# Moving a weight total behind half the output product, and its neighbours

## The chip, the cores and the metric

The kernel runs as the same program on 8 cores of one Trainium2 chip, two of the sixteen batches on each. The time is that of the slowest core in device microseconds; a run of the kernel is judged by the median of several.

## The reference

One layer of a model with three parts, each added to the running rows `x` (16 batches of 64 rows of 512). The second and third parts are where the tail of the kernel is:

```python
x = x + _L0_xattn_ref(_layernorm(x), ctx_1024, ctx_1024, mask, ...)   # 64 queries against 1601 keys
x = x + _L0_attn_ref(_layernorm(x), wq, bq, wk, bk, wv, bv, wo, bo, rot_cos, rot_sin)
x = x + _L0_ffn_ref(_layernorm(x), w_gate, w_up, w_down)

def _weight_quant(w):                    # one scale for a whole weight
    scale = 1.0 / jnp.clip(jnp.mean(jnp.abs(w)), 1e-05)
    return jnp.clip(jnp.round(w * scale), -1.0, 1.0) / scale
def _act_quant(x):                       # one scale for a row
    scale = 127.0 / jnp.clip(jnp.max(jnp.abs(x), axis=-1, keepdims=True), 1e-05)
    return jnp.clip(jnp.round(x * scale), -128.0, 127.0) / scale
gate = silu(_act_quant(x) @ _weight_quant(w_gate).T)
up = _act_quant(x) @ _weight_quant(w_up).T
down = _act_quant(gate * up) @ _weight_quant(w_down).T
```

So each of the three feed-forward weights (2048 by 512) is summed in magnitude over all its elements before any of it can be rounded to -1, 0 or 1.

## The kernel before

Each core holds its two batches as 128 rows. Nothing is scheduled by a planner: every engine runs its own instruction stream in program order, and streams meet at counting semaphores. For the long first part the common order is a list written by hand, `PHASES`, one for each batch and each half of the heads; every engine walks the same list and does its own share of each entry.

In that list a `fill` n is one 128x512 (at the end 128x322, at the start 128x256) block of keys or values: TensorE multiplies it in three products for each of four row chunks, into one of three banks, and one engine empties the bank, adding the bias. Which engine is set by `ON_VECTOR` (L73): numbers in it are emptied by VectorE, the others by ScalarE, in `empty` (L716 on ScalarE, L718 on VectorE). Fill n + 3 waits until fill n is emptied. `scores` are the products with the queries, taken by VectorE (L898); `exp` is ScalarE's exponential (L761) with VectorE's normalisation behind it (L907); `turn` is TensorE's transpose of the probabilities (L419), which ScalarE and VectorE copy out (`lay`, L735 to L740) before the next one may start. `up sum` q is ScalarE's sum of magnitudes of a quarter of the up weight (`act_sum`, L756), which also frees a transfer buffer. `round` and `ternary` turn weights into -1, 0 and 1: GpSimd multiplies a quarter by the scale (`pool_ternary`, L1209), ScalarE takes the rounding constant off again (`act_round`, L811), VectorE clips.

Behind the phases comes the tail, one function for each engine (`pe_tail`, `act_tail`, `dve_tail`). Its order around the change: the projections k, q and v of the second part; ScalarE scales the value row (L829), raises the exponential of the scores (L833), and copies the turned probabilities (L836); VectorE lays the values (`bias_values`, L699); TensorE multiplies probabilities and values (L585); VectorE divides by the row sums (L1126, L1128) into `o_sb`; TensorE turns it in two halves (L594), a copy brings it to `oT2` (L843), and the output product follows in two halves of 256 columns (L499). Then 22 warm products (`pe_warm`, L476, on ones, read by nobody), while VectorE adds the rows (L986), takes the moments and the root, and rounds the rows to `hq`, ScalarE doing half of h3 (L852); TensorE turns `hq` (L605), and the gate and up products follow (L614).

Beside that runs the down weight. ScalarE sums the magnitudes of its four quarters (`act_down_sum`, L802), three of them ahead of the value row and the fourth behind the turned probabilities. `pe_last_sum` (L492) adds the four columns of partial sums over all partitions, each column a product with ones; `dve_mean` (L1029, L1032) makes the scale of it, and GpSimd, waiting for `wscale_ready`, scales the four quarters one behind the other. In ScalarE's stream stand, in this order: `act_round(2, 0)`, `act_round(2, 1)`, the square root of the third normalisation (L771), `act_round(2, 2)`, its half of h3.

The transfers of the down weight's last two quarters, of `bias_o` and of `aw_o` are issued by the sync engine when the first part's last products are done.

Of the kernel before, what the change touches and what calls it, by code (L numbers as in the profile page):

```python
# [21 lines left out]
B_ALL, S, D = 16, 64, 512  # L22
B = B_ALL // CORES
# [5 lines left out]
KC = D // P  # L29
G = D // P  # L30
HG = G // 2
RH = D // (H * DK) * S // H
# [14 lines left out]
QUARTERS = FFN_W // FF  # L47
# [17 lines left out]
for _b in range(B):  # L65
    keys_of = [[("k", _b, j, HG * _half + i) for j in range(TILES) for i in range(HG)] for _half in range(2)]
    if _b == 0:
# [2 lines left out]
    FILLS += [("v", _b, max(j for j in range(TILES) if TILE_C0[j] <= c), c) for c in range(CH)]  # L70
AT = {f: n for n, f in enumerate(FILLS)}
PER_B = len(FILLS) // B
ON_VECTOR = {2, 3, 7, 10, 11, 23, 25, 26, 31, 33, 34, 36, 44, 46, 54, 55}  # L73
FILL_ENGINES = ["dve" if n in ON_VECTOR else "act" for n in range(len(FILLS))]
FILL_BANKS = 3
FB0 = 8 - FILL_BANKS
# [36 lines left out]
             ("outputs", 0), ("fill", 32), ("tile", 3), ("late", (0, 7)), ("fill", 33),  # L113
             ("late", (7, CH)), ("outputs", 1)],
    (1, 0): [("scores", 0), ("fill", 34), ("up sum", 0), ("fill", 35), ("scores", 1), ("up sum", 1), ("mean", 0), ("fill", 36),
             ("up sum", 2), ("scores", 2), ("fill", 37), ("fill", 38), ("scores", 3), ("exp", 0), ("fill", 39), ("exp", 1),
             ("up sum", 3), ("fill", 40), ("turn", 0), ("exp", 2), ("fill", 41), ("round", 0), ("turn", 1), ("exp", 3),
             ("fill", 42), ("turn", 2), ("round", 1), ("ternary", 0), ("fill", 43), ("turn", 3), ("round", 2), ("ternary", 1),
             ("fill", 44)],
# [26 lines left out]
def build(nc, x, ctx, mask, xw_q, xb_q, xw_k, xb_k, xw_v, xb_v, xw_o, xb_o, aw_q, ab_q, aw_k, ab_k, aw_v, ab_v,  # L146
          aw_o, ab_o, rot_c, rot_s, w_gate, w_up, w_down, out):
    with ExitStack() as whole:
# [323 lines left out]
        def pe_warm(pe, times, bank):  # L472

            halves = ones[:, :].bitcast(BF16)
            for n in range(times):
                pe.matmul(PS[:, bank, :].rearrange("p (a n) -> p a n", a=2), halves[:, 0:P],  # L476
                          halves.unsqueeze(1).to_broadcast([P, 2, 2 * P]), start=True, stop=True)
# [8 lines left out]

        def pe_last_sum(pe):

            pe.wait_ge(wpart_ready, 3 * QUARTERS)
            pe.wait_ge(shifted2, 1)  # L490
            for q in range(QUARTERS):
                mm = pe.matmul(total_at[2], ones[:, :], wpart[:, 2, q:q + 1], start=(q == 0), stop=(q == QUARTERS - 1))  # L492
            mm.then_inc(wsummed, 1)

        def pe_project(pe, bank, lhs, w, done, ready=None, cols=slice(0, D)):
            for k in range(KC):
# [26 lines left out]
        def pe_tail(pe):  # L523
# [55 lines left out]
            for half in range(2):  # L579
# [5 lines left out]
                            mm = pe.matmul(PS[S * i:S * i + S, PV_BANKS[half] + par, q % 4 * (DK + 1):(q % 4 + 1) * (DK + 1)],  # L585
                                           pT2[keys, q, S * i:S * i + S], v2[keys, i, q, :], start=True, stop=True)
                mm.then_inc(pv2_done, 1)
            pe_last_sum(pe)
            pe_warm(pe, 1, 7)
            for half in range(2):  # L590
                pe_warm(pe, 1, 7)
                pe.wait_ge(o2_ready, half + 1)
                for k in range(2 * half, 2 * half + 2):
                    mm = pe.transpose(PS[:, OT_BANKS[half], k % 2 * P:(k % 2 + 1) * P], o_sb[:, k * P:(k + 1) * P], ident[:, :])  # L594
                mm.then_inc(o2_turned, 1)
            pe.wait_ge(aw_loaded["o"], 16)
            for bank, cols in zip(O_BANKS, D_HALVES):
                pe_project(pe, bank, lambda k: oT2[:, k, :], aw["o"], z_done,
                           lambda k: pe.wait_ge(oT2_ready, B * (k * 2 // KC + 1)), cols)

            pe_warm(pe, 22, 6)
            for half in range(2):
# [193 lines left out]
        def act_down_sum(act, q):  # L796

            act.wait_ge(raw_loaded["down"][q], 16)
            if q >= 2:

                act.wait_ge(wpart_ready, 2 * QUARTERS + q - 1)
            act.activation(tern(2, q % 2), down_in[q][:, :], ACT.Abs,  # L802
                           accum_out=wpart[:, 2, q:q + 1]).then_inc(wpart_ready, 1)
# [15 lines left out]
        def act_tail(act):  # L819
# [2 lines left out]
            act_sqrt(act, 1)  # L822
            act_table(act, 0, ACT.Exp)
            act.wait_ge(pv_done, 2 * G)
            for q in range(QUARTERS - 1):
                act_down_sum(act, q)
            act.wait_ge(ln_step[1], 8)
            act.wait_ge(qkv_done["v2p"], 1)
# [5 lines left out]
            for half in range(2):  # L834
                act.wait_ge(turned2, half + 1)
                act.activation(pT2[:, 4 * half:4 * half + 4, :].rearrange("p q c -> p (q c)"), PS[:, TURNED_BANKS[half], :],  # L836
                               ACT.Copy).then_inc(pT2_ready, 1)
            act_down_sum(act, QUARTERS - 1)
            act_table(act, 3, ACT.Sqrt)
            for half in range(2):  # L840
                act.wait_ge(o2_turned, half + 1)
                for i in range(B):
                    act.activation(oT2[:, K_HALVES[half], :].rearrange("p k (h i r) -> p i k h r", i=B, r=RH)[:, i],  # L843
                                   PS[:, OT_BANKS[half], 0:D // 2].rearrange("p (k i h r) -> p i k h r", k=KC // 2, i=B,
                                                                             r=RH)[:, i],
                                   ACT.Copy).then_inc(oT2_ready, 1)
            act_round(act, 2, 0)
            act_round(act, 2, 1)
            act_sqrt(act, 2)
# [184 lines left out]
        def dve_total(dve, i):  # L1034
            dve.wait_ge(wpart_ready, QUARTERS * (i + 1))
            dve.tensor_reduce(wsum[:, i:i + 1], wpart[:, i, :], AX.X, ALU.add).then_inc(wsum_ready, 1)
# [21 lines left out]
        def dve_tail(dve):  # L1058
# [63 lines left out]
            for half in range(2):  # L1122
                sums = PS[:, PV_BANKS[half]:PV_BANKS[half] + 2, 0:4 * (DK + 1)].rearrange("p a (q d) -> p a q d", d=DK + 1)
                rl = rl2[:, 8 * half:8 * half + 8].rearrange("p (a q) -> p a q", a=2)
                dve.wait_ge(pv2_done, half + 1)
                dve.reciprocal(rl, sums[:, :, :, DK]).then_inc(rl2_ready, 1)  # L1126
                dve.wait_ge(rl2_ready, half + 1)
                dve.tensor_tensor(o_heads[:, :, 4 * half:4 * half + 4, :], sums[:, :, :, 0:DK],  # L1128
                                  rl.unsqueeze(3).to_broadcast([P, 2, 4, DK]), ALU.mult).then_inc(o2_ready, 1)
            dve_mean(dve, 2)  # L1130
            dve.wait_ge(o_added, 1)
            dve_moments(dve, 2, x_res[:, :], dve_add_half(dve, O_BANKS, z_done, z_added))
# [404 lines left out]
```

## Time and profile before

| what | before |
|---|---|
| median of 3 runs | 273.08 us (272.33 to 273.8) |
| profiled execution, its own time | 273.67 us |
| span of its slowest core (core 4) | 271.6 us |
| spans of the eight cores | 263.4 to 271.6 us |
| TensorE busy | 257.3 us, 95% |
| VectorE busy | 164.4 us, 61% |
| ScalarE busy | 151.1 us, 56% |
| GpSimd busy | 54.0 us, 20% |

The profile describes one execution, on its slowest core unless another is named. Times in rows are microseconds from the start of the core's span. A timeline row gives start, length, engine, line, operation, output and inputs, shape and count, and in brackets how long the engine sat idle ahead of it and what ended the wait. PEld is TensorE's loading of weights. A stretch row gives for each engine its busy time and the instructions that began, then TensorE's granted clock (1.00 is 2.4 GHz, 0.50 is 1.2 GHz), the share of the transfer engines and GB/s. A product of f32 operands stands as two instructions in the tail.

### The profile page before, as it was taken

Reading aid. Unit: us, or ns where it says so; the run is one execution under the profiler, and the core shown is the slowest. Engines: PE = TensorE matmul, PEld = TensorE weight load, DVE = VectorE, ACT = ScalarE, POOL = GpSimd, SP = SyncE. Lnnn points to the kernel's source line nnn. Section 1 sums busy time; section 2 is a strip of 40 time slices with the busy share of each in tenths; the row PEclk is TensorE's granted clock in tenths of the full one; section 3 lists DMA queues with packets and bytes.
Section 4 is the critical chain, followed back from the end, with each engine's and each line's share of the span. In section 5 each row is a group of like instructions: output and inputs, shape, how many; then the busy total and the mean of one; then the engine's idle time right before and its main releaser. Section 6 shows DMA issues by size and latency. Waiting matters only on the chain.

```text
span 271.6 us, 5870 instructions; the slowest of 8 cores (263.4 to 271.6 us)
## 1 busy us (share of the span) xinstructions
PE 257.3 (95%) x2489; PEld 196.8 (72%) x2489; DVE 164.4 (61%) x362; ACT 151.1 (56%) x188; POOL 54.0 (20%) x47
## 2 busy tenths in 40 slices
PE   8699999999999999999999999999999999699975
PEld 3598966688857787887777786588887778484444
DVE  0565477864346756445565567688794577428892
ACT  2566275778412557720359992498513727776561
POOL 1000110000000000000002602050696492455000
PEclk9979999999999999999999999999999999779999
DMA  7999995002004050201998404627928299400001
GB/s 173 238 289 256 345 310 199 2 2 78 0 11 146 0 157 8 91 5 19 299 306 308 154 2 154 205 106 233 331 101 311 88 284 320 166 4 0 0 0 41
DMA packets 10730, 39.01 MB, mean 144 GB/s; under 512 B 1744, under 2 KB 4048, under 8 KB 7248
## 3 DMA queue, kind: packets, MB, share of 16 engines
q1 hardware_dynamic: 10432, 38.37, 44.3%
q10 hardware_dynamic: 272, 0.26, 0.5%
q8 instruction: 20, 0.33, 0.5%
q14 instruction: 6, 0.05, 0.1%
HBM read 38.37 MB, written 0.26 MB: 142 GB/s over the span
## 4 chain that ended last, share of the span: by engine, by line
PE 62%; DMA 16%; DVE 6%; SPq 6%; ACT 6%; issue 2%; DVEq 0%; ACTq 0%
PE PS L351 14%; PE PS L352 12%; PE PS L356 12%; PE PS L419 7%; DMA mask_raw<-in_mask 6%; DMA down_in<-in_w_down 5%; DMA up_in<-in_w_up 5%; PE PS L443 5%; PE PS L404 4%; SPq L1218 3%; PE PS L614 2%; ACT prob L761 2%; PE PS L499 1%; SPq L1231 1%; PE PS L643 1%
## 5 line engine op out<-in xcount | busy, mean ns | idle before, releaser
L351 PE MATMUL PS<-c_hi,wk_hi 128*128 128x512 f32 (+2 forms) x128 | 46.1, 367 | 2.6 <-DVE wk_lo L874 1.8
L352 PE MATMUL PS<-c_hi,wk_lo 128*128 128x512 f32 (+2 forms) x128 | 44.0, 349 | 0.0
L351 PE MATMUL PS<-wv_hi,c_hi 128*128 128x512 f32 (+1 forms) x104 | 42.9, 413 | 0.0
L352 PE MATMUL PS<-wv_hi,c_lo 128*128 128x512 f32 (+1 forms) x104 | 41.2, 396 | 0.0
L898 DVE CUSTOM_DVE_ANT_0 prob<-PS,nmask,nmax 128x402 f32<-128x402 f32 x48 | 27.7, 633 | 11.0 <-PE PS L404 10.7
L356 PE MATMUL PS<-c_lo,wk_hi 128*128 128x512 f32 (+2 forms) x128 | 34.1, 348 | 0.0
L356 PE MATMUL PS<-wv_lo,c_hi 128*128 128x512 f32 (+1 forms) x104 | 32.6, 394 | 0.0
L351 PEld LDWEIGHTS PS<-c_hi,wk_hi 128*128 128x128 f32 x128 | 24.8, 194 | 10.6 <-issue 3.8
L1209 POOL TENSOR_SCALAR up_in<-up_in,wscale 128x2048 f32<-128x2048 f32 x3 | 6.2, 2068 | 111.6 <-DMA up_in<-in_w_gate 111.6
L677 ACT ACTIVATE v_sb<-PS 128x512 f32<-128x512 f32 (+1 forms) x20 | 12.0, 598 | 29.0 <-PE PS L356 28.7
L761 ACT ACTIVATE prob<-prob,nmax 128x1608 f32<-128x1608 f32 x16 | 26.2, 1635 | 1.8 <-DVE nmax L898 1.8
L352 PEld LDWEIGHTS PS<-c_hi,wk_lo 128*128 128x128 f32 x128 | 25.0, 195 | 2.2
L419 PE MATMUL PS<-ident,prob 128*128 128x128 f32 (+1 forms) x208 | 25.4, 273 | 1.1 <-DVE probT L740 0.7
L351 PEld LDWEIGHTS PS<-wv_hi,c_hi 128*128 128x128 f32 (+1 forms) x104 | 19.1, 184 | 9.3 <-ACT v_sb L677 3.1
L419 PEld LDWEIGHTS PS<-ident,prob 128*128 128x128 f32 (+1 forms) x208 | 22.9, 139 | 4.0 <-issue 1.8
L356 PEld LDWEIGHTS PS<-c_lo,wk_hi 128*128 128x128 f32 x128 | 22.9, 194 | 2.8
L874 DVE TENSOR_TENSOR c_lo<-c_raw,c_hi 128x1024 fp32r<-128x1024 f32 (+2 forms) x16 | 15.5, 989 | 12.5 <-ACT c_hi L746 12.4
L735 ACT ACTIVATE probT<-PS 128x1024 f32<-128x1024 f32 x16 | 16.5, 1029 | 11.7 <-PE PS L419 11.7
L356 PEld LDWEIGHTS PS<-wv_lo,c_hi 128*128 128x128 f32 (+1 forms) x104 | 19.1, 184 | 5.1
L352 PEld LDWEIGHTS PS<-wv_hi,c_lo 128*128 128x128 f32 (+1 forms) x104 | 19.2, 184 | 4.2
L907 DVE TENSOR_SCALAR prob<-prob,rinv 128x1608 f32<-128x1608 f32 x16 | 20.8, 1300 | 0.6
L716 ACT ACTIVATE kT<-PS,bk_col 128x512 f32<-128x512 f32 (+2 forms) x22 | 12.6, 585 | 11.2 <-PE PS L356 11.2
(201 smaller groups left out, 402.7 us busy)
## 6 DMA issues: line engine op xcount, KB each, us to landing
c_raw<-in_ctx SPq DMA_DIRECT2D x8, 512.0 KB, 8.1
gate_in<-in_w_gate SPq DMA_DIRECT2D x4, 1024.0 KB, 20.2
up_in<-in_w_up SPq DMA_DIRECT2D x4, 1024.0 KB, 9.6
down_in<-in_w_down SPq DMA_DIRECT2D x4, 1024.0 KB, 12.6
up_in<-in_w_gate SPq DMA_DIRECT2D x3, 1024.0 KB, 7.0
raw_first<-in_w_up SPq DMA_DIRECT2D x2, 1024.0 KB, 6.6
raw_keys<-in_w_up SPq DMA_DIRECT2D x2, 1024.0 KB, 8.4
c_raw<-in_ctx SPq DMA_DIRECT2D x4, 322.0 KB, 8.3
```

What stands on the lines that cost most here:

```text
L351: pe.matmul(psum, lh, rh, start=(half == 0 and i == 0), stop=False)
L352: pe.matmul(psum, ll, rh, start=False, stop=False)
L356: last = pe.matmul(psum, lh, rl, start=False, stop=(half == 1 and i == n - 1))
L419: mm = pe.transpose(PS[0:keys.stop - keys.start, c // 4, c % 4 * P:(c % 4 + 1) * P], prob[s][i][:, keys], ident[:, :])
L443: mm = pe.matmul(dst[DK * i:DK * i + DK, :], v_sb[0:m, c, head:head + DK], probT[s][i][0:m, c, h * S:(h + 1) * S], start=(c == 0 and not ( ...
L677: return eng.activation(dst, src, ACT.Copy)
L716: ins = eng.activation(dst, src, ACT.Identity, bias=bk_col[:, i:i + 1])
L735: ins = eng.activation(dst[:, 0:8, :].rearrange("p c n -> p (c n)"), PS[:, 0:2, :].rearrange("p j n -> p (j n)"), ACT.Copy)
L761: act.activation(prob[s][i][:, 0:S2W], prob[s][i][:, 0:S2W], ACT.Exp, scale=-1.0, bias=nmax[:, i, SB - 1:SB], accum_out=rsum[:, i:i + 1]). ...
L874: dve.tensor_tensor(lo, raw, hi.bitcast(F32), ALU.subtract).then_inc(ready, 1)
L898: dve.tensor_tensor_reduce(prob[s][i][:, keys], PS[:, i, 0:SW], nmask[:, keys], 1.0, nmax[:, i, n - 1:n] if n else BIG, ALU.add, ALU.min, ...
L907: dve.tensor_scalar(prob[s][i][:, 0:S2W], prob[s][i][:, 0:S2W], rinv[:, i:i + 1], None, ALU.mult).then_inc(prob_ready, 1)
```

## The change

Three fills of batch 1, the numbers 39, 41 and 43, are emptied by VectorE instead of ScalarE, and the third up sum stands behind fill 38 instead of ahead of the third scores. In the tail ScalarE sums the third and fourth quarter of the down weight behind the turned probabilities. The copies of the turned output to `oT2` go from ScalarE to VectorE, behind its two divisions. VectorE then adds the four partial sums of the down weight (`dve_total`, as for the other two weights), and TensorE's `pe_last_sum` is one product of that column with ones, placed between the two halves of the output product; three warm products ahead of the turn of `o_sb` are gone.

```diff
--- before.py
+++ after.py
@@ -70,7 +70,7 @@
     FILLS += [("v", _b, max(j for j in range(TILES) if TILE_C0[j] <= c), c) for c in range(CH)]
 AT = {f: n for n, f in enumerate(FILLS)}
 PER_B = len(FILLS) // B
-ON_VECTOR = {2, 3, 7, 10, 11, 23, 25, 26, 31, 33, 34, 36, 44, 46, 54, 55}
+ON_VECTOR = {2, 3, 7, 10, 11, 23, 25, 26, 31, 33, 34, 36, 39, 41, 43, 44, 46, 54, 55}
 FILL_ENGINES = ["dve" if n in ON_VECTOR else "act" for n in range(len(FILLS))]
 FILL_BANKS = 3
 FB0 = 8 - FILL_BANKS
@@ -113,7 +113,7 @@
              ("outputs", 0), ("fill", 32), ("tile", 3), ("late", (0, 7)), ("fill", 33),
              ("late", (7, CH)), ("outputs", 1)],
     (1, 0): [("scores", 0), ("fill", 34), ("up sum", 0), ("fill", 35), ("scores", 1), ("up sum", 1), ("mean", 0), ("fill", 36),
-             ("up sum", 2), ("scores", 2), ("fill", 37), ("fill", 38), ("scores", 3), ("exp", 0), ("fill", 39), ("exp", 1),
+             ("scores", 2), ("fill", 37), ("fill", 38), ("up sum", 2), ("scores", 3), ("exp", 0), ("fill", 39), ("exp", 1),
              ("up sum", 3), ("fill", 40), ("turn", 0), ("exp", 2), ("fill", 41), ("round", 0), ("turn", 1), ("exp", 3),
              ("fill", 42), ("turn", 2), ("round", 1), ("ternary", 0), ("fill", 43), ("turn", 3), ("round", 2), ("ternary", 1),
              ("fill", 44)],
@@ -486,11 +486,8 @@
 
         def pe_last_sum(pe):
 
-            pe.wait_ge(wpart_ready, 3 * QUARTERS)
-            pe.wait_ge(shifted2, 1)
-            for q in range(QUARTERS):
-                mm = pe.matmul(total_at[2], ones[:, :], wpart[:, 2, q:q + 1], start=(q == 0), stop=(q == QUARTERS - 1))
-            mm.then_inc(wsummed, 1)
+            pe.wait_ge(wsum_ready, 3)
+            pe.matmul(total_at[2], ones[:, :], wsum[:, 2:3], start=True, stop=True).then_inc(wsummed, 1)
 
         def pe_project(pe, bank, lhs, w, done, ready=None, cols=slice(0, D)):
             for k in range(KC):
@@ -585,10 +582,7 @@
                             mm = pe.matmul(PS[S * i:S * i + S, PV_BANKS[half] + par, q % 4 * (DK + 1):(q % 4 + 1) * (DK + 1)],
                                            pT2[keys, q, S * i:S * i + S], v2[keys, i, q, :], start=True, stop=True)
                 mm.then_inc(pv2_done, 1)
-            pe_last_sum(pe)
-            pe_warm(pe, 1, 7)
             for half in range(2):
-                pe_warm(pe, 1, 7)
                 pe.wait_ge(o2_ready, half + 1)
                 for k in range(2 * half, 2 * half + 2):
                     mm = pe.transpose(PS[:, OT_BANKS[half], k % 2 * P:(k % 2 + 1) * P], o_sb[:, k * P:(k + 1) * P], ident[:, :])
@@ -597,6 +591,8 @@
             for bank, cols in zip(O_BANKS, D_HALVES):
                 pe_project(pe, bank, lambda k: oT2[:, k, :], aw["o"], z_done,
                            lambda k: pe.wait_ge(oT2_ready, B * (k * 2 // KC + 1)), cols)
+                if bank == O_BANKS[0]:
+                    pe_last_sum(pe)
 
             pe_warm(pe, 22, 6)
             for half in range(2):
@@ -822,7 +818,7 @@
             act_sqrt(act, 1)
             act_table(act, 0, ACT.Exp)
             act.wait_ge(pv_done, 2 * G)
-            for q in range(QUARTERS - 1):
+            for q in range(QUARTERS - 2):
                 act_down_sum(act, q)
             act.wait_ge(ln_step[1], 8)
             act.wait_ge(qkv_done["v2p"], 1)
@@ -835,15 +831,9 @@
                 act.wait_ge(turned2, half + 1)
                 act.activation(pT2[:, 4 * half:4 * half + 4, :].rearrange("p q c -> p (q c)"), PS[:, TURNED_BANKS[half], :],
                                ACT.Copy).then_inc(pT2_ready, 1)
-            act_down_sum(act, QUARTERS - 1)
+            for q in range(QUARTERS - 2, QUARTERS):
+                act_down_sum(act, q)
             act_table(act, 3, ACT.Sqrt)
-            for half in range(2):
-                act.wait_ge(o2_turned, half + 1)
-                for i in range(B):
-                    act.activation(oT2[:, K_HALVES[half], :].rearrange("p k (h i r) -> p i k h r", i=B, r=RH)[:, i],
-                                   PS[:, OT_BANKS[half], 0:D // 2].rearrange("p (k i h r) -> p i k h r", k=KC // 2, i=B,
-                                                                             r=RH)[:, i],
-                                   ACT.Copy).then_inc(oT2_ready, 1)
             act_round(act, 2, 0)
             act_round(act, 2, 1)
             act_sqrt(act, 2)
@@ -1127,6 +1117,13 @@
                 dve.wait_ge(rl2_ready, half + 1)
                 dve.tensor_tensor(o_heads[:, :, 4 * half:4 * half + 4, :], sums[:, :, :, 0:DK],
                                   rl.unsqueeze(3).to_broadcast([P, 2, 4, DK]), ALU.mult).then_inc(o2_ready, 1)
+            for half in range(2):
+                dve.wait_ge(o2_turned, half + 1)
+                for i in range(B):
+                    dve.tensor_copy(oT2[:, K_HALVES[half], :].rearrange("p k (h i r) -> p i k h r", i=B, r=RH)[:, i],
+                                    PS[:, OT_BANKS[half], 0:D // 2].rearrange("p (k i h r) -> p i k h r", k=KC // 2, i=B,
+                                                                              r=RH)[:, i]).then_inc(oT2_ready, 1)
+            dve_total(dve, 2)
             dve_mean(dve, 2)
             dve.wait_ge(o_added, 1)
             dve_moments(dve, 2, x_res[:, :], dve_add_half(dve, O_BANKS, z_done, z_added))
```

## Rows read from the trace of the kernel before

**Rows 1.** The list of cores, three of the eight.

```profile
core 4: 271.6 us, clock 0.981
...
core 6: 270.0 us, clock 0.992
core 7: 270.3 us, clock 0.981
```

**Rows 2.** The chain that ended last, core 4 (start us, length us, what).

```profile
215.70 14.15 DMA down_in<-in_w_down
...
252.45 6.23 PE PS L614 x28
```

**Rows 3.** Timeline of TensorE, core 4, first half of batch 1.

```profile
139.88 0.50 PE L351 MATMUL PS<-c_hi,wk_hi 128*128 128x512 f32 x1
...
159.24 1.61 PE L419 MATMUL PS<-ident,prob 128*128 128x128 f32 x13 [0.36 <-DVE probT L740]
160.61 0.39 PE L351 MATMUL PS<-c_hi,wk_hi 128*128 128x322 f32 x1
```

**Rows 4.** Timeline of core 4 in the tail.

```profile
229.23 1.20 PE L513 MATMUL PS<-aw_v_hi,hT_lo 128*128 128x512 f32 x4
...
229.88 1.91 ACT L802 ACTIVATE tern_down<-down_in 128x2048 bf16<-128x2048 f32 x1 [1.69 <-DMA down_in<-in_w_down]
...
233.03 1.12 PE L563 MATMUL PS<-ident,p 128*128 128x128 f32 x4 [1.57 <-ACT p L833]
...
239.10 0.42 DVE L1128 TENSOR_TENSOR o_sb<-PS,rl 128x256 f32<-128x256 f32 x1
...
250.44 0.51 ACT L852 ACTIVATE h<-h,qs 128x256 f32<-128x256 f32 x1 [1.10 <-DVE qs L1145]
```

**Rows 5.** Timeline of core 6 in the tail.

```profile
233.46 0.69 ACT L829 ACTIVATE v_row<-PS,root 128x512 f32<-128x512 f32 x1 [0.90 <-PE PS L513]
...
239.01 1.05 PE L492 MATMUL PS<-wpart,ones 128*128 128x1 f32 x8
...
239.49 0.42 DVE L1128 TENSOR_TENSOR o_sb<-PS,rl 128x256 f32<-128x256 f32 x1
...
240.62 8.02 POOL L1209 TENSOR_SCALAR down_in<-down_in,wscale 128x2048 f32<-128x2048 f32 x4 [3.09 <-DVE wscale L1032]
240.77 0.88 ACT L843 ACTIVATE oT<-PS 128x128 f32<-128x128 f32 x4 [0.48 <-PE PS L594]
...
241.36 3.69 PE L499 MATMUL PS<-aw_o,oT 128*128 128x256 f32 x16 [0.19 <-ACT oT L843]
...
244.88 4.91 PE L476 MATMUL PS<-ones 128*128 128x512 bf16 x22
...
246.55 1.90 ACT L811 ACTIVATE tern_down<-down_in 128x2048 bf16<-128x2048 f32 x1
...
247.62 1.02 DVE L1002 SCALAR_TENSOR_TENSOR root<-root,root,root 128x1 f32<-128x1 f32 x1
...
249.38 0.51 ACT L852 ACTIVATE h<-h,qs 128x256 f32<-128x256 f32 x1 [0.94 <-DVE qs L1145]
...
250.12 0.49 PE L605 MATMUL PS<-ident_b,hq 128*128 128x128 bf16 x4 [0.32 <-DVE hq L1152]
```

**Rows 6.** Stretches of 1 us, core 4 (columns named in the answer's head: clock behind POOL).

```profile
232.00:233.00 1.00, 0.00 (x0) 0.00 (x0) 0.51 (x1) 1.00 (x3) 0.08 (x1) 0.69 1.01 426
...
235.00:236.00 1.00, 1.00 (x32) 0.67 (x35) 0.00 (x0) 0.11 (x1) 0.88 (x1) 0.61 0.08 16
```

**Rows 7.** Timeline of VectorE and ScalarE, core 4, evacuation and third up sum.

```profile
124.73 0.75 DVE L718 TENSOR_SCALAR kT<-PS,bk_col 128x512 f32<-128x512 f32 x1 [1.77 <-PE PS L356]
...
140.56 1.92 ACT L756 ACTIVATE up_in<-up_in 128x2048 f32<-128x2048 f32 x1 [1.68 <-DMA up_in<-in_w_up]
```

**Rows 8.** Timeline of core 7 in the tail.

```profile
237.13 0.43 DVE L1128 TENSOR_TENSOR o_sb<-PS,rl 128x256 f32<-128x256 f32 x1
...
248.13 0.51 ACT L852 ACTIVATE h<-h,qs 128x256 f32<-128x256 f32 x1 [0.75 <-DVE qs L1145]
```

## Prediction

> **What bounds the kernel now.** I read the list of cores first, because the time is that of the slowest one. Core 4 sets it with 271.6 us, cores 7 and 6 are only 1.3 and 1.6 us behind [rows 1]; a gain that only core 4 has is worth 1.3 us at most. Then the chain that ended last: TensorE nearly throughout to 215.7 us, then 14.15 us of transfer of the down weights, then a tail of short steps from engine to engine [rows 2]. So I read two stretches instruction by instruction: the second batch's first half (139 to 163 us), where the diff moves work between ScalarE and VectorE, and the tail from 229 us, on cores 4, 6 and 7.
>
> In the first stretch the reader is to see TensorE stand still for ScalarE and VectorE. From the start of fill 39 at 139.88 to the start of fill 44 at 160.61 lie 20.7 us [rows 3]. The work in it is four fills of 512 columns (0.232 us a product, 2.8 us each), one of 322 (1.8 us) and four turns of 1.4 us, 18.6 us. So 2.1 us are waiting, for example the 0.36 us ahead of the turn at 159.24 [rows 3].
>
> In the tail three things are to be seen. On core 4 the third down sum waited 1.69 us for its transfer and ran from 229.88 to 231.79, while the value product it delays had ended at 230.43 [rows 4]; on core 6 the value row itself waited for TensorE, so the sum delays nothing there [rows 5]. Second, TensorE stood idle behind this on core 4, and its granted clock fell to half (1.2 GHz) from 232.4 to 235.8 [rows 6]. Third, the down weights: once the scale is known GpSimd scales four quarters, from 240.62 on core 6 and in 8.02 us, and ScalarE rounds three of them *ahead* of its half of the rounded rows h3 [rows 5]. Before, that chain ends at 248.45 and h3 starts at 249.38: 0.93 us of slack. This slack is what the change spends.
>
> **The change, part by part.**
>
> *Fills 39, 41 and 43 to VectorE, the third up sum two fills later.* ScalarE sheds three evacuations. It also empties fills 37 and 38 ahead of the up sum that waits for its transfer until 140.56 and takes 1.92 us, so the first exp starts at 142.5, when that sum ends. VectorE pays 0.75 us for an evacuation of 512 columns [rows 7], in places where it waits for ScalarE anyway; without that cover each would be paid on the path. I stepped the list of the phase through on core 4 with the durations of its rows: turn 1 no longer waits for anything but TensorE, turn 2 waits about 0.5 us for VectorE, whose normalisation runs into GpSimd's scaling, and turn 3 starts at 157.95 instead of 159.24. Gain: 1.3 us on core 4, by the same steps 1.6 on core 6 and 1.4 on core 7. Bounds: nothing, and all 2.1 us of waiting [rows 3]. TensorE is the chain from there to 215.7, and the transfers behind it are triggered by its fills, so I carry the gain through.
>
> *Third down sum behind the turned probabilities.* On core 4 the value row can start at 230.5 rather than 231.79, and exp, the turn that TensorE began at 233.03 [rows 4] and all behind it come 1.1 us earlier. Cores 6 and 7: nothing. The fourth sum then ends 1.9 us later, as it is queued behind the third (1.91 us [rows 4]). On core 6 it had ended before its products began at 239.01 [rows 5], so it now ends by 240.9, about when VectorE has finished its new copies (240.85, below) and well before the total is wanted at 242.35. That is its cover; each 0.1 us beyond it would be paid in the scale.
>
> *Eight sum products and three warm products out, the copies to VectorE.* On core 6 o_sb is complete at 239.91 [rows 5]. VectorE's copy of 128x128 out of PSUM is not in the trace; bounds are ScalarE's 0.22 us (0.88 for four [rows 5]) and half the 0.75 of a fill. I take 0.22, the same size and source. First pair done 240.4, the second 240.85, the output product starts at 240.5 instead of 241.36 and, with the total between its halves, ends at 244.45 instead of 245.05: 0.6 us gained at the last product. With the dearer copies it is 0.3.
>
> *The scale is now behind half the product.* Half of 3.69 us is 1.85: 242.35. The total as one product is two instructions of 0.13 (1.05 for eight [rows 5]): 242.6. From the end of the sum products to GpSimd's start are 0.56 us, as before: it starts at 243.15 instead of 240.62, 2.55 us later. Queued behind it: four GpSimd scalings, and on ScalarE, in order, two roundings, the square root of the last normalisation, a third rounding, then h3. The third rounding ended 7.83 us after GpSimd's start [rows 5], now 251.0. So h3 starts at 251.0 instead of 249.38, a loss of 1.6 us on core 6, although its own chain got 0.6 us earlier. That is one end.
>
> The other end is the Newton step L1002 (three small SBUF operands). On core 6 it took 1.02 us for one column, to the very end (248.64) of the last GpSimd scaling [rows 5]. Now the root follows the second rounding, at 249.2, and the step is issued at about 249.5, while the fourth scaling runs (to 243.15 + 8.02 = 251.2). If it is held, h3 starts 0.74 us after that as before, at 251.9: a loss of 2.5 us. I take 2.5, by the row of that step on that core; it escapes if it is issued 0.2 us earlier, between two scalings. The Trainium skill, SBUF — State Buffer, "Who interferes with whom", states that a VectorE instruction with two SBUF inputs and a GpSimd instruction that reads SBUF exclude each other for a whole instruction; by that rule the step is always held and the loss is the 2.5 us, without it the 1.6 us could stand.
>
> Core 7: o_sb at 237.56 [rows 8]; GpSimd starts 3.25 us later (239.91 to 243.15 above) and h3 8.75 us after that (243.15 to 251.9), at 249.55 against 248.13: 1.4 us lost, if TensorE runs at full clock. At 1.2 GHz the half product takes twice as long (3.4 us) and the loss is 3.0. I take 2.2 between. Core 4: o_sb at 239.52, h3 at 251.5 against 250.44 [rows 4]: 1.1 to 2.7, I take 1.9.
>
> *What the removed warm products covered.* The 22 warm products behind the output product last 4.91 us [rows 5]; they now end at 249.4, while the turn of the quantised rows comes 0.74 us after h3 starts, 252.65: idle 3.2 us instead of 0.33. On core 4 an idle stretch of 1.57 us (231.46 to 233.03) went with the half clock [rows 4, 6]. The next work is the gate and up products, 6.23 us at full clock [rows 2]; a half-clock stretch like that of 3.4 us, of which 2.0 to 3.4 us fall into them, costs 1.0 to 1.7 us. Bounds 0 and 1.7, I take 1.2.
>
> **Sum.** Core 4: 271.6 − 1.3 − 1.1 + 1.9 = 271.1. Core 6: 270.0 − 1.6 + 2.5 = 270.9. Core 7: 270.3 − 1.4 + 2.2 = 271.1. With three cores so close the slowest is some 0.3 above: 271.4; plus 1.2 for the clock, 272.6, which is 1.0 above the span before. The profiled execution took 273.67 us, 2.1 over its span and 0.6 over the median of 273.08, so I lay the difference on the median: 274.1 us.
>
> **Rivals.**
>
> *The scale hides (faster).* If the Newton step slips between two scalings and the clock holds in the output product and behind it, core 4 ends at 271.6 − 2.4 + 0.2 = 269.4 and core 6 at 270.0 − 1.6 + 1.6 = 270.0: 1.6 us gained, 271.5 at the median, down to 271.0 with the whole waiting of the first stretch recovered. For it: two parts of the change do remove waits on the path. Against: the row of the held step, and idle time that grows tenfold. It decides when GpSimd starts less than about 1.5 us later than before, or the clock stays up.
>
> *It cancels.* The late scale costs what I say, but the half-clock stretch misses the gate and up products: 271.4 on the slowest core, 272.9 us. This is also what comes out if the first stretch gives its upper bound.
>
> *The clock is lost twice.* Without the warm products, core 6 too runs the output product at 1.2 GHz (1.6 us more: 272.5) and then the gate products (1.2 more): 273.7, 2.1 above before, 275.2 to 276 us.
>
> **How the numbers follow.** Forecast 0.40, hides 0.22, cancels 0.23, lost twice 0.15. A change within 0.5% (271.7 to 274.45 us) is about what a measurement here cannot tell from none. Faster is the first rival, 0.22. The forecast lies just inside the bound, its own range 273.2 to 275.2; I put half of it on either side: same 0.23 + 0.20 = 0.43, slower 0.20 + 0.15 = 0.35. The range, 271.3 to 275.9, leaves out one in ten at each end, the fully recovered first stretch below and two lost clocks with no gain in the first stretch above.
>
> **What would show it.** Turn 3 of that stretch 1 to 1.6 us earlier, and no ScalarE wait at TensorE. The value row right behind its last product on the core where it was late. Output product starting about 0.6 us after o_sb, GpSimd's scaling 3 us or more after it. Two roundings ending after VectorE's root is ready, so the square root late, the Newton step near 1.7 us long, h3 right behind them. A gap of 2 to 3 us between the last of the 22 warm products and the turn, and half clock afterwards. I am wrong if the square root still waits for VectorE, or if the gate products keep 6.2 us.

## The result and the profile after

The changed kernel took 276.1 us (median of 20 runs, 274.46 to 288.89); the kernel before, run beside it, 273.78 us (20 runs; its 273.08 ahead of the prediction is the median of three). The ratio of the runs is 1.0102, 95% interval 1.0070 to 1.0133: **1.0% slower, 2.8 us**, where 1.0 us was predicted. Executions in which the records show one die slowed down are left out of the ratio, so it need not equal that of the two medians, which lie 2.3 us apart.

The profiled execution took 274.49 us, 1.6 us less than the median, so its spans don't show the whole loss. Nor is it always the same core that sets the time: over the 20 executions each of the eight is the slowest at least once. The list of cores, to be held against [rows 1] (span, mean granted clock):

```profile
core 1: 272.1 us, clock 0.971
...
core 4: 271.9 us, clock 0.970
...
core 6: 271.1 us, clock 0.969
core 7: 271.7 us, clock 0.974
```

The slowest core is only 0.5 us longer than before. Over all eight cores the last instruction ends 2.2 us later in the mean, 0.5 us of it picked up ahead of the first stretch in the table. There this execution had a granted clock of 0.81 for a while on all eight cores (last section). The change touches nothing there, and no profile of the four kernels built on it shows that clock. I therefore compare stages as means over eight cores (us, one profiled execution each, read off the timelines; "the end" is the end of the last instruction of VectorE):

| stage | before | after | difference |
|---|---|---|---|
| last scores product to turn 3, first half of batch 1 | 18.75 | 17.72 | −1.03 |
| end of value product to o_sb | 7.22 | 6.58 | −0.64 |
| o_sb complete to first output product | 2.13 | 0.60 | (inside the next but one) |
| o_sb complete to GpSimd's scaling | 1.00 | 3.42 | (inside the next) |
| o_sb complete to h3 | 10.73 | 12.15 | +1.42 |
| idle, last warm product to turn of the quantised rows | 0.12 | 3.45 | (inside the above) |
| gate and up products | 7.03 | 8.53 | (inside the next) |
| first gate product to the end | 16.97 | 18.85 | +1.88 |

The four stretches that don't overlap add up to 1.6 us of loss; the rest of the 2.8 this execution doesn't show. The first stretch on core 4, TensorE's timeline, first of the kernel before and then of the one after (start, length, engine, line, operation):

```profile
139.01 0.93 PE L404 MATMUL PS<-kT,qT 32*64 32x402 f32 x16
```

```profile
139.30 0.93 PE L404 MATMUL PS<-kT,qT 32*64 32x402 f32 x16
...
157.69 1.58 PE L419 MATMUL PS<-ident,prob 128*128 128x128 f32 x13
```

From the end of the scores product to turn 3 it was 19.30 us (159.24 of [rows 3] less 139.94); now it is 17.46, and ScalarE ends no wait of TensorE. The gain is there. The tail of core 1, the slowest core, answers to [rows 4] and [rows 5]:

```profile
235.28 0.42 DVE L1118 TENSOR_TENSOR o_sb<-PS,rl 128x256 f32<-128x256 f32 x1
235.66 1.06 DVE L1123 COPY oT<-PS 128x128 f32<-128x128 f32 x4
...
236.30 1.97 PE L496 MATMUL PS<-aw_o,oT 128*128 128x256 f32 x8
...
238.10 0.28 PE L490 MATMUL PS<-wsum,ones 128*128 128x1 f32 x2
...
238.24 1.97 PE L496 MATMUL PS<-aw_o,oT 128*128 128x256 f32 x8
...
238.93 7.98 POOL L1206 TENSOR_SCALAR down_in<-down_in,wscale 128x2048 f32<-128x2048 f32 x4 [4.77 <-DVE wscale L1022]
...
240.05 4.91 PE L476 MATMUL PS<-ones 128*128 128x512 bf16 x22
...
240.94 3.86 ACT L807 ACTIVATE tern_down<-down_in 128x2048 bf16<-128x2048 f32 x2 [2.98 <-POOL down_in L1206]
...
244.71 0.19 ACT L767 ACTIVATE root<-root 128x1 f32<-128x1 f32 x1
...
245.13 1.79 DVE L992 SCALAR_TENSOR_TENSOR root<-root,root,root 128x1 f32<-128x1 f32 x1
...
247.66 0.51 ACT L842 ACTIVATE h<-h,qs 128x256 f32<-128x256 f32 x1 [0.75 <-DVE qs L1142]
...
248.40 0.61 PE L601 MATMUL PS<-ident_b,hq 128*128 128x128 bf16 x4 [3.44 <-DVE hq L1149]
```

Read downwards: o_sb is complete at 235.70, the output product starts 0.60 us later, the total sits between its halves, and GpSimd starts at 238.93, 3.23 us after o_sb (0.71 on core 6 before: 239.91 to 240.62 of [rows 5]). The root comes behind two roundings, the Newton step runs 1.79 us, and h3 starts 11.96 us after o_sb. The 22 warm products have ended by then: TensorE idles 3.44 us. What that does to its clock, core 4 (stretch, length, busy TensorE, weight loads, VectorE, ScalarE, GpSimd, then granted clock, DMA share, GB/s):

```profile
246.00:247.00 1.00, 0.00 (x0) 0.00 (x0) 0.88 (x2) 0.66 (x1) 0.66 (x1) 1.00 0.00 0
247.00:254.00 7.00, 5.85 (x17) 2.09 (x18) 4.80 (x16) 3.06 (x5) 0.00 (x0) 0.51 0.00 0
254.00:259.00 5.00, 5.00 (x28) 2.65 (x27) 3.76 (x6) 2.46 (x4) 0.00 (x0) 1.00 0.00 0
...
264.00:268.00 4.00, 4.00 (x27) 3.15 (x26) 0.69 (x2) 1.19 (x2) 0.00 (x0) 0.57 0.00 0
```

The clock falls to half (1.2 GHz) at 247.2, still inside the idle stretch, stays there for 6.8 us, and falls again from 264.2 to 267.6, in the down products. On this core the way from the first gate product to the end takes 20.24 us, 16.42 before. All eight cores run gate and up products partly at half clock (7.36 to 9.40 us each, before 6.86 to 7.09); five, before three, do so in the down products (5.6 to 5.8 us instead of 4.17).

### The profile page after: what moved, and what is told of

It is laid out like the page before. It is cut to its first block, busy times and chain, and to the rows that moved or that the text cites. A ratio compares the mean times of both kernels' runs of the same rounds, so it can differ in the third digit from the quotient of the medians.

```text
span 271.7 us, 5853 instructions; the slowest of 8 cores (266.4 to 272.1 us)
## 1 busy us (share of the span) xinstructions
PE 256.9 (95%) x2480; PEld 196.2 (72%) x2480; DVE 166.5 (61%) x370; ACT 148.4 (55%) x181; POOL 51.9 (19%) x47
## 4 chain that ended last, share of the span: by engine, by line
PE 58%; DMA 15%; DVE 9%; ACT 7%; SPq 6%; issue 3%; POOLq 1%; POOL 0%; DVEq 0%; ACTq 0%
PE PS L351 12%; PE PS L352 11%; PE PS L356 11%; PE PS L419 7%; DMA mask_raw<-in_mask 6%; DMA up_in<-in_w_up 5%; DMA aw_v<-in_aw_v 4%; PE PS L404 4%; PE PS L443 3%; SPq L1215 3%; PE PS L496 3%; PE PS L610 3%; ACT prob L757 2%; ACT up_in L752 1%; POOLq L148 1%
## 5 line engine op out<-in xcount | busy, mean ns | idle before, releaser
L731 ACT ACTIVATE probT<-PS 128x1024 f32<-128x1024 f32 x16 | 16.4, 1024 | 12.9 <-PE PS L419 12.9
L897 DVE TENSOR_SCALAR prob<-prob,rinv 128x1608 f32<-128x1608 f32 x16 | 20.2, 1265 | 0.6
L735 DVE COPY probT<-PS 128x512 f32<-128x512 f32 x16 | 11.0, 687 | 11.3 <-PE PS L419 11.2
```

What stands on the lines that cost most here:

```text
L731: ins = eng.activation(dst[:, 0:8, :].rearrange("p c n -> p (c n)"), PS[:, 0:2, :].rearrange("p j n -> p (j n)"), ACT.Copy)
L735: eng.tensor_copy(dst[:, 8:12, :].rearrange("p c n -> p (c n)"), PS[:, 2, :])
L897: dve.tensor_scalar(prob[s][i][:, 0:S2W], prob[s][i][:, 0:S2W], rinv[:, i:i + 1], None, ALU.mult).then_inc(prob_ready, 1)
```

## The experiments

All kernels compute the whole reference. Two theories stood against each other: the late weight total is the loss (h3 late, and behind it the idle stretch and the clock), or a single sub-cause is, which can be undone by itself (the held Newton step; the clock). The kernel before ran beside each of them: at 273.78 us beside after, at 271.39 beside phase_only, late_total, warm36 and newton_scalar, at 271.59 beside the other four. So kernels are to be compared by their ratios, not by their microseconds.

| kernel | us | ratio to before, 95% | o_sb to h3 | idle before the turn | cores at half clock in output / gate / down products |
|---|---|---|---|---|---|
| before | | | 10.73 | 0.12 | 5 / 0 / 3 |
| after | 276.10 | 1.0102 (1.0070 to 1.0133) | 12.15 | 3.45 | 1 / 8 / 5 |
| phase_only | 270.62 | 0.9961 (0.9929 to 0.9994) | 10.04 | 0.33 | 1 / 0 / 3 |
| late_total | 276.13 | 1.0171 (1.0129 to 1.0214) | 12.88 | 3.44 | 0 / 8 / 6 |
| warm36 | 272.96 | 1.0067 (1.0037 to 1.0097) | 13.06 | 0.41 | 6 / 0 / 7 |
| newton_scalar | 272.98 | 1.0076 (1.0049 to 1.0103) | 10.84 | 2.5 | 2 / 8 / 8 |
| quarter | 272.95 | 1.0069 (1.0034 to 1.0104) | 11.23 | 2.5 | 1 / 8 / 4 |
| idle_alone | 273.81 | 1.0080 (1.0044 to 1.0117) | 9.88 | 3.22 | 2 / 7 / 5 |
| phase_newton | 271.29 | 0.9980 (0.9941 to 1.0019) | 9.95 | 0.65 | 3 / 0 / 6 |
| combined | 269.37 | 0.9932 (0.9893 to 0.9971) | 10.48 | 0.24 | 4 / 0 / 1 |

The last three columns are from one profiled execution each; that of combined took 271.92 us, 2.55 over its median. h3 is counted from the first of its two halves to start. That is VectorE's on all cores of newton_scalar and on four of combined; ScalarE's half starts 11.51 and 10.82 us after o_sb there, in the mean. A core counts as half clock where output, gate or down products take over 4.3, 7.3 or 5.0 us; in late_total the output products contain the four one-column products, and its 4.58 us are all at full clock.

**phase_only**: the kernel before with the first part of the diff alone.

```diff
-ON_VECTOR = {..., 36, 44, 46, 54, 55}
+ON_VECTOR = {..., 36, 39, 41, 43, 44, 46, 54, 55}
-... ("fill", 36), ("up sum", 2), ("scores", 2), ("fill", 37), ("fill", 38), ("scores", 3), ...
+... ("fill", 36), ("scores", 2), ("fill", 37), ("fill", 38), ("up sum", 2), ("scores", 3), ...
```

> The kernel before with only the move of fills 39, 41 and 43 to VectorE and of the third up sum. Theory (TensorE waits less for ScalarE there): the four turns of that half batch span 11.6 to 12.5 us instead of 12.1 to 13.0, the time falls by 0.5 to 1.2 us, to about 273. Rival (VectorE, held by GpSimd's scalings, becomes the one that is late, or later transfers take the gain back): no change or up to 0.5 us slower.

Faster by 0.39%, 1.06 us of 271.4 (0.2 to 1.9). The stretch up to turn 3 takes 17.69 us against 18.75: 1.06 us as well. That agrees with a gain carried to the end in full, though the interval is too wide to show it.

**late_total**: the kernel before with its four one-column products moved between the halves of the output product, nothing else.

```diff
-            pe_last_sum(pe)
             pe_warm(pe, 1, 7)
...
+                if bank == O_BANKS[0]:
+                    pe_last_sum(pe)
```

> The kernel before with one edit: the four products of the down weight's total stand between the two halves of the output product instead of ahead of the turn of the attention's output. Sums, copies on ScalarE and warm products stay. Theory (the late scale alone makes the loss): GpSimd's scaling starts 2 to 3 us later after the last o_sb, h3 1 to 2 us later, TensorE idles 1.5 us or more before the turn of the quantised rows, and half clock follows in the gate products; time up by 1.5 to 3.5 us. Rival (the copies on VectorE, the moved sums or the three removed warm products make the loss): within 0.7 us of the kernel before.

Slower by 1.7%, 4.6 us (3.5 to 5.8, from six runs), above the 1.5 to 3.5 that were expected: this one edit makes more than the whole loss. The tail of its core 4:

```profile
239.13 0.95 PE L492 MATMUL PS<-wpart,ones 128*128 128x1 f32 x8
...
240.64 7.99 POOL L1210 TENSOR_SCALAR down_in<-down_in,wscale 128x2048 f32<-128x2048 f32 x4 [6.37 <-DVE wscale L1033]
...
246.83 1.80 DVE L1003 SCALAR_TENSOR_TENSOR root<-root,root,root 128x1 f32<-128x1 f32 x1
249.37 0.51 ACT L853 ACTIVATE h<-h,qs 128x256 f32<-128x256 f32 x1 [0.75 <-DVE qs L1146]
...
250.11 0.49 PE L606 MATMUL PS<-ident_b,hq 128*128 128x128 bf16 x4 [3.45 <-DVE hq L1153]
```

The held Newton step (1.80) and the idle 3.45 us are both there without any other part of the change. Against before, h3 comes 2.15 us later after o_sb, and the way from the first gate product to the end is 2.00 us longer: 4.15 of the 4.6 us.

**warm36**: after, with more warm products, so that TensorE has work up to the turn.

```diff
-            pe_warm(pe, 22, 6)
+            pe_warm(pe, 36, 6)
```

> The changed kernel with 36 instead of 22 warm products behind the output product, everything else as changed. Theory (the late scale leaves TensorE idle for about 3.4 us, and the half clock that follows is where most of the time went): the idle stretch ahead of the turn of the quantised rows shrinks below 0.5 us, gate products to the end take 16.4 to 17.2 us as before the change (18.9 us on the mean of the cores after it), and the time comes down by 1.5 to 2.5 us, to about 274. Rival (the clock falls for another reason, the lost time lies in the chain of roundings alone): gate to end stays near 18.9 us, the time stays at 276.

The idle stretch is gone and the gate products run at full clock on all cores (7.03 us). Yet only about a third of the loss comes back, and by the intervals even that isn't certain. From the first gate product to the end it is still 17.81 us in the mean, more than the 16.4 to 17.2 expected, because of the down products. Core 4, its timeline and then its stretches (TensorE alone: busy, granted clock, DMA share, GB/s):

```profile
230.84 3.62 PE L496 MATMUL PS<-aw_o,oT 128*128 128x256 f32 x8
...
234.44 1.97 PE L496 MATMUL PS<-aw_o,oT 128*128 128x256 f32 x8
...
244.61 0.49 PE L601 MATMUL PS<-ident_b,hq 128*128 128x128 bf16 x4 [0.43 <-DVE hq L1149]
```

```profile
231.00:234.00 3.00, 3.00 (x8) 0.50 0.03 5
...
258.00:261.00 3.00, 3.00 (x19) 0.52 0.00 0
```

The first half of the output product runs at half clock (3.62 us against 1.97 for the second), as on five more cores, and delays the total behind it: GpSimd starts 4.33 us after o_sb instead of 3.42. The down products run at half clock on seven cores. The 14 added products come after the output product and can't slow it; in the profiles of after and of newton_scalar, with the same code ahead of it, it ran at full clock on seven and six cores. What makes the difference stays open. The price of the idle stretch can't be read from this run alone.

**newton_scalar**: after, with the Newton step in a form that reads one tile and two per-partition scalars.

```diff
-dve.scalar_tensor_tensor(out=r[3], in0=r[2], scalar=r[0], in1=r[1], op0=mult, op1=add)
+dve.tensor_scalar(r[3][:, :], r[2][:, :], r[0][:, 0:1], r[1][:, 0:1], ALU.mult, ALU.add)
```

> The changed kernel with the Newton step of the normalisations written as an operation with two scalar operands for each partition instead of one with two tensor inputs; same result. Theory (the step is held by GpSimd's running scaling because it reads two tensors): it takes 0.2 us instead of 1.79, h3 starts right behind the third rounding, 0.6 to 0.8 us earlier after GpSimd's start, and the time falls by 0.5 to 1.2 us. Rival (something else holds VectorE there): the step or its successor still ends with GpSimd's last scaling, no change in time.

Core 1, from the third rounding on:

```profile
237.96 7.98 POOL L1205 TENSOR_SCALAR down_in<-down_in,wscale 128x2048 f32<-128x2048 f32 x4 [4.59 <-DVE wscale L1021]
...
244.02 1.91 ACT L807 ACTIVATE tern_down<-down_in 128x2048 bf16<-128x2048 f32 x1
244.15 0.27 DVE L992 TENSOR_SCALAR root<-root,root,root 128x1 f32<-128x1 f32 x1
...
245.16 0.92 DVE L1144 TENSOR_SCALAR h<-h,qs 128x256 f32<-128x256 f32 x1
245.84 0.49 ACT L842 ACTIVATE h<-h,qs 128x256 f32<-128x256 f32 x1
...
246.47 0.53 PE L601 MATMUL PS<-ident_b,hq 128*128 128x128 bf16 x4 [2.49 <-DVE hq L1148]
```

The step takes 0.27 us at the same place, under the same GpSimd scaling. It gives back 0.9 us from GpSimd's start to the first gate product (9.94 instead of 10.85 in the mean), not the whole 1.5: the third rounding, to 245.93, now holds ScalarE's half of h3, and VectorE's half takes 0.92 us instead of the 0.35 that it takes in the timelines where GpSimd has finished, to 0.14 us after the end of the scaling (245.94). Those were the two ends of the predicted loss, 1.6 and 2.5: they lie 0.9 apart. In time it is 0.7 us by the ratios, which the intervals don't separate from after. The Trainium skill, SBUF — State Buffer, "Who interferes with whom", states that a VectorE instruction with two SBUF inputs can't run beside a GpSimd instruction that reads SBUF, while one with a single SBUF input, outside its two-port modes, can. Both forms agree with it: 1.79 us with two tensor inputs, 0.27 with one. Idle stretch and half clock remain (2.5 us; all eight cores).

**quarter**: after, with the total behind four of the 16 output products instead of eight.

```diff
+            def oT2_part(bank):
+                def ready(k):
+                    if bank == O_BANKS[0] and k == KC // 2:
+                        pe_last_sum(pe)
+                    pe.wait_ge(oT2_ready, B * (k * 2 // KC + 1))
+                return ready
...
-                           lambda k: pe.wait_ge(oT2_ready, B * (k * 2 // KC + 1)), cols)
-                if bank == O_BANKS[0]:
-                    pe_last_sum(pe)
+                           oT2_part(bank), cols)
```

> The changed kernel with the total as one product a step earlier: behind the first two of the four row chunks of the output product's first half, no other edit. Theory (each microsecond of the scale's lateness is paid once in h3, and part of it again as half clock): GpSimd starts about 1.0 us earlier behind the last o_sb (2.2 instead of 3.2 us where TensorE runs at full clock), h3 follows one to one, the idle stretch ahead of the turn falls from 3.45 to about 2.5 us; time 0.8 to 1.8 us under the changed kernel, that is 0 to 0.7% over the kernel before. Rival (the roundings or VectorE set h3 however early the scale is): h3 moves by less than half of that.

Core 4:

```profile
234.64 1.10 PE L496 MATMUL PS<-aw_o,oT 128*128 128x256 f32 x4
235.58 0.28 PE L490 MATMUL PS<-wsum,ones 128*128 128x1 f32 x2
...
236.42 7.98 POOL L1211 TENSOR_SCALAR down_in<-down_in,wscale 128x2048 f32<-128x2048 f32 x4 [4.55 <-DVE wscale L1027]
...
245.14 0.51 ACT L847 ACTIVATE h<-h,qs 128x256 f32<-128x256 f32 x1 [0.75 <-DVE qs L1147]
...
245.88 0.61 PE L606 MATMUL PS<-ident_b,hq 128*128 128x128 bf16 x4 [2.58 <-DVE hq L1154]
```

On the seven cores with the output product at full clock, GpSimd starts 2.37 us after o_sb (after: 3.24) and h3 11.10 us after it (11.96): 0.87 us earlier (1.0 expected) gives 0.86 us back. So h3 follows the scale one to one, with everything between unchanged. The time, 0.9 us under after by the ratios, isn't separated from it by the intervals.

**idle_alone**: the kernel before with fewer warm products, so the idle stretch without the late total.

```diff
-            pe_warm(pe, 22, 6)
+            pe_warm(pe, 8, 6)
```

> The kernel before with 8 instead of 22 warm products behind the output product, no other edit: the scale is as early as before, TensorE just stands idle for about 3.2 us ahead of the turn of the quantised rows. Theory (idle time there costs half clock in the gate, up and down products): gate products to the end take 18.3 to 19.5 us instead of 17.0 on the mean of the cores, time up by 1.2 to 2.5 us (0.4 to 0.9%) although nothing on the path is longer. Rival (the clock falls behind the late scale for another reason): within 0.3% of the kernel before.

Slower by 0.80% (0.44 to 1.17), 2.2 us, while nothing ahead of h3 became slower. That is the price of the idle stretch by itself. In its profile the granted clock of cores 4 and 5 was 0.81 in parts of the tail, so I read cores 0 to 3 only (the columns of the table have all eight); core 1, its timeline, then its stretches:

```profile
235.20 1.89 PE L476 MATMUL PS<-ones 128*128 128x512 bf16 x8
...
239.69 0.51 ACT L852 ACTIVATE h<-h,qs 128x256 f32<-128x256 f32 x1 [0.94 <-DVE qs L1145]
...
240.43 0.61 PE L605 MATMUL PS<-ident_b,hq 128*128 128x128 bf16 x4 [3.34 <-DVE hq L1152]
```

```profile
242.00:247.00 5.00, 5.00 (x15) 0.58 0.00 0
...
257.00:262.00 5.00, 4.43 (x31) 0.71 0.00 0
```

The pattern of after, both falls. Cores 1, 2 and 3 take 19.7 to 20.2 us from the first gate product to the end; core 0, with the same idle 3.35 us, kept full clock and took 16.20. So the loss is not certain on each core, but the slowest of eight sets the time.

**phase_newton** is the kernel before with the phase, the scalar form of the Newton step and 19 warm products; **combined** is after with the total of quarter, the scalar form and 27 warm products.

```diff
-            pe_warm(pe, 22, 6)
+            pe_warm(pe, 19, 6)   # phase_newton
+            pe_warm(pe, 27, 6)   # combined
```

> The kernel before with the phase part, the Newton step with two scalar operands, and 19 instead of 22 warm products, so that they end as much earlier as the turn may come. Theory: on cores at full clock the step no longer waits for GpSimd's last scaling, h3 starts up to 0.9 us earlier; with the phase part 0.5 to 0.9% faster than the kernel before. Rival (the third rounding already set h3, or the shorter run of warm products costs the clock): as the phase part alone, 0.4% faster, or slower than that.

> The changed kernel with the earlier total (behind two row chunks), the Newton step with two scalar operands, and 27 warm products. Theory: GpSimd starts 2.2 us behind the last o_sb, h3 about 10.2 us behind it as before the change, idle under 0.7 us, gate to end back near 17 us; what stays are the phase part and the value row that no longer waits for the late down sum: 0.4 to 0.9% faster than the kernel before. Rival (the copies on VectorE or the longer stretch without warm products cost the clock in the output product as they did with 36 warm products): within 0.4% of the kernel before or slower.

phase_newton is not told apart from no change, nor from phase_only. In the mean h3 comes hardly earlier than with the phase alone (9.95 against 10.04), but that mean hides two things. On the three cores with the whole output product at full clock h3 starts 8.73 us after o_sb, where the five such cores of phase_only, all with the step held, took 9.47: the step gives 0.74 us, as expected. On the other five of phase_newton that product ran partly at half clock, and h3 took 10.6 to 10.8, with the step at 0.27 us there too. combined is the fastest of all, 0.7% under the kernel before; from phase_only its interval doesn't separate it. Core 2:

```profile
233.95 7.99 POOL L1210 TENSOR_SCALAR down_in<-down_in,wscale 128x2048 f32<-128x2048 f32 x4 [5.74 <-DVE wscale L1026]
...
240.15 0.27 DVE L997 TENSOR_SCALAR root<-root,root,root 128x1 f32<-128x1 f32 x1
...
241.84 0.49 ACT L847 ACTIVATE h<-h,qs 128x256 f32<-128x256 f32 x1
...
242.47 0.53 PE L606 MATMUL PS<-ident_b,hq 128*128 128x128 bf16 x4 [0.56 <-DVE hq L1153]
```

With the scale earlier, the step free and the idle stretch covered, gate and up products run at 7.03 us everywhere and the way from the first gate product to the end is 16.55 us in the mean (18.85 after).

## Why the prediction was wrong

The forecast was 274.1 us and a loss of 1.0 us, within what can't be told from no change; the loss is 2.8 us (1.9 to 3.6), outside that bound. The time is 0.2 us above the range of 271.3 to 275.9. Of the 2.0 us between 276.1 and 274.1, 0.7 are the median that the sum was laid on (273.08 of three runs, 273.78 beside after).

- **The phase held.** Predicted 1.3, 1.6 and 1.4 us on cores 4, 6 and 7; from the last scores product to turn 3 they gained 1.84, 1.60 and 0.57, all cores 1.03 in the mean. On cores 6 and 7 the granted clock was 0.81 for 4.9 us of this stretch (143.5 to 148.4 on core 7) with TensorE busy throughout, which by my estimate took some 0.9 us of their gain (4.9 times 0.19).
- **The third down sum held, with an addition.** On core 4 the value row waits 0.10 us instead of 1.36: 1.26 us, predicted 1.1. But from the value row to o_sb that core gained another 1.27 us (6.46, the figure of most cores, instead of 7.73): the half clock of [rows 6] went with the wait, and the granted clock is 1.00 from 230 to 236 us. It was read there and not counted as something that the edit gives back.
- **The output product held**: 0.60 us after o_sb, as worked out, with VectorE's copies at 0.27 us each (0.22 taken). Also not foreseen: it ran at full clock on seven cores, before on three. It now follows o_sb without a pause of 2 us; whether that is the reason isn't shown, as warm36 has the same code there and half clock on six.
- **The late scale held to a tenth in its steps, not in its loss on every core.** GpSimd 3.23 us after o_sb (3.25), Newton step 1.79 us (1.7), h3 11.96 us after o_sb (12.0). On core 6 the loss is 2.50 us (2.5); on core 7, whose half product ran at half clock, 2.83 (2.2, bound 3.0; twice 1.85 would have been 3.7 rather than 3.4, and it took 3.41); on core 4 1.04 (1.9, bound 1.1). The 0.93 us of slack that the prediction read on core 6 was that of the roundings alone: h3 followed GpSimd's start by 8.76 us on cores 5 and 6 before and by 8.72 after, since the Newton step was held there already, so these two had none. The other six had 9.88 to 10.38 us.
- **The idle stretch held, its price failed.** 3.45 us idle (3.2), and half clock in the gate products, as forecast. The step that failed is the size of the clock term: "a half-clock stretch like that of 3.4 us", 1.2 us, at most 1.7. The stretch that followed was 6.8 us long on core 4, twice that of [rows 6], and a second one of 3.4 us lay in the down products, for which the sum had no term. The 6.23 us of [rows 2] were short as well: they are the 28 of 36 gate and up products that lay on the chain, and the stage took 7.09 us on core 4. From the first gate product to the end core 4 lost 3.8 us, core 3 3.9, core 6 3.55, the mean over eight cores 1.88; idle_alone prices the idle stretch at 2.2 us by itself (1.2 to 3.2).
- **Why the span came out all the same.** 272.6 us was forecast, 272.1 measured, and that is luck. On core 4 three misses cancel: phase, value row and clock ahead of o_sb gave 4.4 us instead of 2.4, the late scale took 1.0 instead of 1.9, and the clock took 3.8 instead of 1.2. Other cores had the loss without core 4's gain; core 1, sixth before, is now the slowest, 2.9 us of its 6.3 picked up ahead of the first stretch in the table. The sum was also laid on cores 4, 6 and 7 alone, although core 0 was second before with 270.6 us, and which core is slowest changes from execution to execution.
- **The rival "the clock is lost twice"** had the time nearly right (275.2 to 276) and the place wrong: it put the first loss into the output product, which became faster. It is the gate products and then the down products.

Open: why the down products fall to half clock again on some cores; why the output product does in some executions; and what the third sum, the copies and the removed products are worth together. By difference (after, less phase_only and late_total) they give 0.3%, with intervals as wide as the figure. The median execution of after, 1.6 us longer than the profiled one, wasn't seen in a profile.

## What to carry to other kernels

Ahead of moving a product on which a long chain of another engine hangs, follow that chain to its end with its slack: here 1.0 us of slack in the mean (from GpSimd's start to h3 9.73 us before, 8.73 after), and none on two cores, stood against a move of 2.4 us, and late_total shows that moving the total alone cost 4.6. A sum worked out on the slowest core of one execution is to be repeated for all eight. Warm products are sized for the time they were written for; whatever makes the next stage later also has to lengthen them, and the price of not doing so is to be measured by removing them alone. Where a short VectorE step meets long GpSimd work, try a form with scalar operands: here it gave 0.7 to 0.9 us on the way to the gate products where the step was held, but no run shows a gain in time for it alone.

## What the runs showed of the hardware

- In after, an idle stretch of TensorE of about 3.4 us was followed by half clock for 3.4 to 6.8 us, and on five of eight cores by a second half-clock stretch of about 3.4 us some 10 us later, with the full clock granted between (254 to 264 us on core 4).
- A shorter idle stretch did the same: 2.0 to 2.6 us in newton_scalar and quarter were followed by half clock in the gate products on all eight cores. With 1.0 us or less, in before, phase_only, warm36, phase_newton and combined, no core had it there.
- One core (core 0 of idle_alone) idled 3.35 us and kept full clock throughout.
- In the profiled execution of after the granted clock was 0.81 early on, under dense products: for 15.2 us on each of cores 0 to 3, from about 18 to 34 us, and for 7.7 us on each of cores 4 to 7, from about 20 to 27 us. On core 1 of the kernel before it was 1.00 from 16 to 36. Core 1, TensorE in stretches of 2 us (busy, granted clock, DMA share, GB/s), after:

```profile
16.00:18.00 2.00, 2.00 (x13) 1.00 0.98 292
...
22.00:24.00 2.00, 2.00 (x10) 0.81 1.06 357
...
34.00:36.00 2.00, 2.00 (x19) 1.00 1.12 395
```

The Trainium skill, TensorE: Matmul & The Clock Gate, "Seeing it yourself", describes a current limit that holds a whole die at 13/16 of the clock. The 0.81 agrees with that figure, and the equal lengths on the four cores of a die agree with a whole die; no run here varies its cause.
